# A graph kernel's first gather stage: basis product per group of sixteen tiles, its sums added one group later

### What is the reference?

```python
# N=6250 nodes, E=100000 edges sorted by dst, D=128, 32 relations, 8 bases
W_rel = einsum('rb,bdf->rdf', w_comp, weight)
agg = segment_sum(h[src] * norm, etype * N + dst)      # per relation and node
node_repr = einsum('rnd,rdf->nf', agg.reshape(32, N, 128), W_rel)
node_repr = node_repr + h_bias + h @ loop_weight
x = layernorm(x + relu(node_repr))
# second layer: gathers of x, two batch norms over edges, fc1, segment mean, residual, layer norm
```

### What does the change do?

One basis product covers the sixteen tiles of a group in one PSUM bank and is issued in the group after, between that group's first two and last two chunks. VectorE adds all sixteen sums of a group during the next one. The last group has its product in two halves, and both halves' additions stand behind the loop. The copies (`zs`) have two whole groups of room for that, and the coefficient lookup goes to bank 7, beside the loop product, and is scaled after the loop product is added.

```diff
--- before.py
+++ after.py
@@ -179,7 +179,7 @@
         xT = sb("xT", [P, 2, WPB * D])
         bst = sb("bst", [P, 2, WPB * D])
 
-        BIG_N = 15 * 1024
+        BIG_N = 18 * 1024
         BIG = sb("BIG", [P, BIG_N])
         at = [0]
 
@@ -207,7 +207,7 @@
         at[0] = 0
         coef = part(NC * TPC * TPR * B).rearrange("p (t k) -> p t k", k=B)
         soh = part(2 * TPP * ZW).rearrange("p (s t k n) -> p s t k n", s=2, t=TPP, k=B)
-        zs = part(2 * TPP * ZW).rearrange("p (s t k n) -> p s t k n", s=2, t=TPP, k=B)
+        zs = part(2 * TPG * ZW).rearrange("p (s t k n) -> p s t k n", s=2, t=TPG, k=B)
         sohx = part(ZW).rearrange("p (k n) -> p k n", k=B)
         zsx = part(ZW).rearrange("p (k n) -> p k n", k=B)
         gx = part(D)
@@ -716,7 +716,7 @@
                 take(pe, rel_oh_ready)
                 for b in range(TPR):
                     for a in range(3):
-                        mm = pe.matmul(PS[:, 4, 2 * P + b * TPC * B:2 * P + (b + 1) * TPC * B], rel_oh[:, b * TILE:(b + 1) * TILE],
+                        mm = pe.matmul(PS[:, 7, 2 * P + b * TPC * B:2 * P + (b + 1) * TPC * B], rel_oh[:, b * TILE:(b + 1) * TILE],
                                        wbd_p[:, a, :], start=(a == 0), stop=(a == 2), skip_group_check=True)
                 return mm
             pe.wait_ge(wT_done, 1)
@@ -737,12 +737,13 @@
                                        soh[:, p, TPC * c + q, :, :].rearrange("p k n -> p (k n)"), start=True, stop=True)
                     mm.then_inc(z_ready, 1)
 
-            def basis_product(p, coef_too):
+            def basis_product(h, half=None):
+
+                tiles = slice(0, TPG) if half is None else slice(TPP * half, TPP * (half + 1))
+                bank = 4 + (1 - h if half == 1 else h)
                 take(pe, seg_free)
-                if coef_too:
-                    look_up_coef()
                 for b in range(B):
-                    mm = pe.matmul(PS[:, 4 + p, 0:TPP * TWIN], basis[:, b, :], zs[:, p, :, b, :],
+                    mm = pe.matmul(PS[:, bank, tiles.start * TWIN:tiles.stop * TWIN], basis[:, b, :], zs[:, h, tiles, b, :],
                                    start=(b == 0), stop=(b == B - 1), skip_group_check=True)
                 mm.then_inc(seg_ready, 1)
 
@@ -766,23 +767,25 @@
                         tile_windows(pe, g, tile, whole_group)
                     scaled_sums(h, use, 0)
                     if not (isinstance(g, int) and g == 0):
-                        basis_product(1, False)
+                        basis_product(1 - h)
                     reached(pe, "pe", x_in[h], 16 * (use + 1))
                     take(pe, loop_done)
                     pe.transpose(PS[:, 7, 0:P], xn[:, h, 0:D], ident[:, :]).then_inc(xwT_ps, 1)
                     if last(g, NG):
                         scaled_sums(h, use, 1, (0,))
                         take(pe, z_copied)
-                        basis_product(0, False)
+                        basis_product(h, 0)
                     else:
                         scaled_sums(h, use, 1)
-                        basis_product(0, h == 0)
                     take(pe, xwT_ready)
-                    pe.matmul(PS[:, 7, P:2 * P], loop_s[:, :], XT[:, bass.ds(g * TNODES, TNODES)], start=True, stop=True).then_inc(loop_ps, 1)
+                    mm = pe.matmul(PS[:, 7, P:2 * P], loop_s[:, :], XT[:, bass.ds(g * TNODES, TNODES)], start=True, stop=True, skip_group_check=True)
+                    if h == 0 and not last(g, NG):
+                        mm = look_up_coef()
+                    mm.then_inc(loop_ps, 1)
                 by_pairs(pe, NG, one)
                 scaled_sums((NG - 1) % 2, NG // 2, 1, (1,), copied=False)
                 take(pe, z_copied, 2)
-                basis_product(1, False)
+                basis_product((NG - 1) % 2, 1)
             by_width(pe, widest_tile(pe), add_messages)
 
 
@@ -970,12 +973,12 @@
 
             def copy_z(g, h, use):
                 for k in range(CPG):
-                    p, c = k // 2, k % 2
+                    c = k % 2
                     take(act, z_ready)
                     act.sem_inc(g_free, 1)
                     if c == 1:
                         act.sem_inc(soh_free, 1)
-                    act.activation(zs[:, p, TPC * c:TPC * (c + 1), :, :].rearrange("p (a q) k n -> p a (q k n)", a=2),
+                    act.activation(zs[:, h, TPC * k:TPC * (k + 1), :, :].rearrange("p (a q) k n -> p a (q k n)", a=2),
                                    PS[:, 2 * c:2 * c + 2, 0:2 * ZW], ACT.Copy).then_inc(z_copied, 1)
                     if k == 2:
                         take(act, xwT_ps)
@@ -1225,7 +1228,7 @@
                 tiles = bass.ds(c * TPC * TPR, TPC * TPR)
                 nrm = normT[:, tiles].rearrange("p (q b o) -> p q b o", q=TPC, o=1).to_broadcast([P, TPC, TPR, B])
                 step(dve.tensor_tensor(coef[:, tiles, :].rearrange("p (q b) k -> p q b k", q=TPC),
-                                       PS[:, 4, 2 * P:2 * P + TPC * TPR * B].rearrange("p (b q k) -> p q b k", b=TPR, q=TPC),
+                                       PS[:, 7, 2 * P:2 * P + TPC * TPR * B].rearrange("p (b q k) -> p q b k", b=TPR, q=TPC),
                                        nrm, ALU.mult))
             one_hot_types()
             take(dve, coef_ps)
@@ -1249,10 +1252,10 @@
                 if j == TPP - 1:
                     ins.then_inc(soh_ready, 1)
 
-            def add_tile(at, p, t):
+            def add_tile(at, bank, t):
                 acc = ACC[:, bass.ds(at, TWIN)]
                 take(dve, added)
-                dve.tensor_tensor(acc, acc, PS[:, 4 + p, t * TWIN:(t + 1) * TWIN], ALU.add).then_inc(added, 1)
+                dve.tensor_tensor(acc, acc, PS[:, bank, t * TWIN:(t + 1) * TWIN], ALU.add).then_inc(added, 1)
 
             def add_messages(wide_tiles):
                 def tile(g, h):
@@ -1277,24 +1280,22 @@
                     return one
 
                 def half(g, h, use, p):
-                    first = isinstance(g, int) and g == 0 and p == 0
-                    before = TPG * g - TPP if p == 0 else TPG * g
+                    first = isinstance(g, int) and g == 0
                     more = not last(g, NG)
                     if more and h == 0 and p == 0:
                         one_hot_types()
                     if not first:
-                        starts = firsts_of(dve, before, TPP)
-                        take(dve, seg_ready)
-                        if more and h == 0 and p == 1:
-                            scale_coef(use + 1)
+                        starts = firsts_of(dve, TPG * g - TPG + TPP * p, TPP)
+                        if p == 0:
+                            take(dve, seg_ready)
                     if more:
                         take(dve, soh_free)
                     for j in range(TPP):
                         if not first:
-                            add_tile(starts[j], 1 - p, j)
+                            add_tile(starts[j], 4 + 1 - h, TPP * p + j)
                         if more:
                             scaled_hot(g + 1, p, j)
-                    if not first:
+                    if not first and p == 1:
                         take(dve, added)
                         dve.sem_inc(added, 1)
                         dve.sem_inc(seg_free, 1)
@@ -1305,20 +1306,21 @@
                     half(g, h, use, 0)
                     half(g, h, use, 1)
                     acc = ACC[:, bass.ds(g * TNODES, TNODES)]
-                    if last(g, NG):
-                        last_starts.extend(firsts_of(dve, TPG * NG - TPP, TPP))
                     take(dve, loop_ps)
                     take(dve, added)
                     dve.scalar_tensor_tensor(out=acc, in0=PS[:, 7, P:2 * P], scalar=bn_in[:, 4:5], in1=acc,
                                              op0=ALU.add, op1=ALU.add).then_inc(added, 1)
                     take(dve, added)
                     dve.sem_inc(added, 1)
+                    if h == 0 and not last(g, NG):
+                        scale_coef(use + 1)
                     dve.sem_inc(loop_done, 1)
-                last_starts = []
                 by_pairs(dve, NG, one)
-                take(dve, seg_ready)
-                for t in range(TPP):
-                    add_tile(last_starts[t], 1, t)
+                for p in range(2):
+                    starts = firsts_of(dve, TPG * (NG - 1) + TPP * p, TPP)
+                    take(dve, seg_ready)
+                    for j in range(TPP):
+                        add_tile(starts[j], 4 + (NG - 1 + p) % 2, TPP * p + j)
 
             for p in range(2):
                 for j in range(TPP):
@@ -1334,7 +1336,6 @@
             dve.sem_inc(added, 1)
             by_width(dve, widest_tile(dve), add_messages)
             take(dve, added)
-            take(dve, seg_free)
 
             dve.sem_inc(a_free, 2)
             dve.sem_inc(dig_free, 2)
```

### What did one profiled run look like?

One profiled execution on the slowest core, in us unless ns is written; L12 is line 12 of the kernel. 1 busy time (PEld: TensorE's weight loads), 2 busy tenths in 40 slices (PEclk: granted clock), 3 DMA queues, 4 the chain that ended last, 5 costly groups with the idle time before them and its releaser, 6 DMA issues. The chain is left out here.

```text
span 2636.4 us, 42972 instructions
## 1 busy us (share of the span) xinstructions
PE 1910.0 (72%) x10210; PEld 1424.2 (54%) x10211; DVE 1349.9 (51%) x3581; ACT 632.8 (24%) x1031; POOL 1595.1 (61%) x1718
## 2 busy tenths in 40 slices
PE   4776767776767676666666666666666998999995
PEld 4766666666666666332232222322222334999994
DVE  5443443444344343654444444444444777777775
ACT  3211111111111115311111111111111665444443
POOL 6777777777777771777777777777777000910003
PEclk9888888888888889655555555555555999999998
DMA  4222222222222222543333334333333787344442
GB/s 105 72 72 64 72 63 72 71 64 72 72 63 72 67 54 57 172 129 115 113 116 127 113 111 130 114 111 123 120 113 106 271 285 240 114 151 149 143 143 65
DMA packets 131548, 295.72 MB, mean 112 GB/s; under 512 B 35837, under 2 KB 78354, under 8 KB 119200
## 3 DMA queue, kind: packets, MB, share of 16 engines
q1 hardware_dynamic: 73200, 140.32, 16.7%
q0 software_dynamic: 50176, 102.86, 15.2%
q10 hardware_dynamic: 8112, 51.91, 4.8%
HBM read 231.77 MB, written 63.18 MB: 112 GB/s over the span
## 5 line engine op out<-in xcount | busy, mean ns | idle before, releaser
L655 POOL DMA_INDIRECT G<-btab,srcT x784 | 741.5, 946 | 297.8 <-issue 181.2
L641 POOL DMA_INDIRECT G<-in_x,srcT x784 | 747.7, 954 | 246.8 <-issue 180.5
L736 PE MATMUL PS<-BIG,G 128*128 128x192 f32 x1568 | 354.3, 378 | 278.1 <-PEq L56 276.7
L736 PEld LDWEIGHTS PS<-BIG,G 128*128 128x128 f32 x1568 | 296.3, 218 | 310.8 <-issue 310.2
L848 PE MATMUL PS<-ident,G 128*128 128x128 f32 x784 | 213.2, 427 | 339.2 <-PEq L56 339.2
L1398 DVE TENSOR_SCALAR ohT<-PS,node_col 80x512 bf16<-80x512 f32 x196 | 146.4, 747 | 496.2 <-DVEq L56 496.2
L978 ACT ACTIVATE BIG<-PS 128x768 f32<-128x768 f32 x196 | 159.0, 811 | 793.6 <-ACTq L56 789.4
L848 PEld LDWEIGHTS PS<-ident,G 128*128 128x128 f32 x784 | 140.5, 217 | 358.9 <-issue 358.9
L1246 DVE SCALAR_TENSOR_TENSOR BIG<-PS,dst0T,BIG 128x192 f32<-128x192 f32 x784 | 323.3, 415 | 10.0 <-issue 5.1
L745 PE MATMUL PS<-BIG 128*128 128x192 f32 x1568 | 327.1, 370 | 1.4 <-PEq L56 1.4
L1046 ACT ACTIVATE BIG<-PS 128x512 f32<-128x512 f32 x196 | 117.0, 597 | 847.0 <-ACTq L56 847.0
(11 more groups left out here) (177 smaller groups left out, 1859.0 us busy)
## 6 DMA issues: line engine op xcount, KB each, us to landing
spill<-BIG ACTq DMA_DIRECT2D x49, 1024.0 KB
BIG<-spill SPq DMA_DIRECT2D x94, 512.0 KB, 5.3
BIG<-spill SPq DMA_DIRECT2D x47, 1024.0 KB, 4.9
G<-in_x,srcT POOLq DMA_INDIRECT x784
G<-btab,srcT POOLq DMA_INDIRECT x784
typ_i<-in_edge_type SPq DMA_DIRECT2D x97, 128.0 KB
BIG<-atab SPq DMA_DIRECT2D x196, 60.0 KB, 1.8
atab<-BIG SPq DMA_DIRECT2D x12, 384.0 KB, 2.8
```

Of the source, the lines that this page charges most:

```text
L641: nc.gpsimd.indirect_dma_start(out=G[:, g % 2, t, :], out_offset=None, in_=x, in_offset=bass.IndirectOffsetOnAxis(ap=srcT[:, TPG * g + t:T ...
L655: nc.gpsimd.indirect_dma_start(out=G[:, g % 2, t, :], out_offset=None, in_=btab[:, :], in_offset=bass.IndirectOffsetOnAxis(ap=srcT[:, TPG ...
L736: mm = pe.matmul(PS[:, 2 * c + q // 2, (q % 2) * ZW:(q % 2 + 1) * ZW], G[:, h, TPC * k + q, :], soh[:, p, TPC * c + q, :, :].rearrange("p ...
```

### What were the times without the change?

| | before |
|---|---|
| median of three runs, us | 2636.98 |
| all runs, us | 2635.33 to 2637.2 |
| profiled execution, its own time, us | 2638.18 |
| its span, us | 2636.4 |
| mean granted TensorE clock | 0.758 |
| busy: TensorE / VectorE / ScalarE / GpSimd, us | 1910.0 / 1349.9 / 632.8 / 1595.1 |

### Faster or slower?

New time over old: 1.0017, so close to no change.

The changed kernel takes 2642.55 us (median of 31 runs, 2638.24 to 2646.98), and the kernel before, timed beside it, 2637.64 (median of 31 runs). The ratio is 1.0017, 95% interval 1.0012 to 1.0023. The kernel is slower by 4.9 us between the medians, or by 4.5 us (3.2 to 6.1) by the ratio. One of the 31 runs of the kernel before took 4711.8 us and the others 2634.65 to 2642.16; the ratio is of fast runs, which leaves that one out. The profiled execution took 2644.37 us, its span is 2642.5 us and its mean granted clock 0.744 (0.758 before).

The account below looks back on a forecast made before the run. The prediction took GpSimd's gather issue, one each 1.25 us, to set the stage's pace, with only the stage's end on the path: 2637 + 5 = 2642 us. It predicted 2641.8 us, 8 times in 10 between 2637.0 and 2645.5.

Parts of the forecast that it names:

- The pace of the groups: First gather stage, 48 groups: GpSimd issues a gather each 1.25 us, 20 us a group, no buffer late; nothing gained.
- What TensorE saves: Product in the groups: sixteen 384-column instructions replace 32 of 192; at most a tenth of 102.3 us back, into a wait.
- The end of the stage: Last group: VectorE's four runs of eight additions end near 1014 to 1015; residual starts some 5 us later.
- The likeliest of the three outcomes: Whole kernel: time within 0.2% (5.3 us) of before, chance 0.55; slower had 0.38, faster 0.07.
- That it stays: After the first gather stage: tables and second gather wait for the residual, so its 5 us delay stays in the time.
- The way to the other side: Table stage and after: fewer, longer products keep TensorE's clock higher, giving back 5 us and 5 more: 2632 us; faster 0.07.

Follow-up runs that it names:

- the changed kernel's second trace: The changed kernel itself, unaltered, run again beside the old stage with the new last group: 2640.15 us, ratio to the kernel before 1.0025 (1.0015 to 1.0036).

### Why was the prediction right?

The main cause is the new order of the last group of the first gather stage. VectorE has to make 32 additions there, where it had 24, and it begins them 1.4 us after the last gather's issue, where it began 1.1 us before it, because they wait for a product of sixteen tiles and not of eight. The residual that follows starts 17.9 us after that gather's issue, not 13.7, and the next stage waits for it. With the new order in the last group alone, and the 48 groups before as they were, the kernel was 1.0017 times the old one (1.0008 to 1.0026), the ratio of the whole change (1.0017, 1.0012 to 1.0023). With the change left in all groups, but the last group's big product issued one chunk earlier, 1.0006 were left (0.9997 to 1.0015).

Of the 4.2 us, 2.5 are the later beginning. The other 1.7 are eight more additions with their gap, 3.8 us, less some 2.1 us of waits that fell away. That the beginning weighs more than the count was also seen with three quarters of the big product left out: all 32 additions were made, begun 2.3 us before the last gather's issue, and the residual started 14.2 us after it.

**The pace of the groups.** The prediction held that GpSimd's issue of gathers, one each 1.25 us, sets the pace, and that no buffer is late. That was right: first to last gather took 985.5 us before and 986.0 us after, and 984.9 us with three quarters of the product left out. Each gather is reported as 0.95 us, and by that GpSimd has a quarter of its time free (227.1 of 300 us busy). But the starts stayed 1.25 us apart in all three traces, also where TensorE was busy 45 us less in 300, so no run shows that this free time can be used.

**What TensorE saves.** The prediction gave the fewer, longer instructions at most a tenth of the product's 102.3 us in 300, into a wait. The product came to 94.1 us, 8% less. The prediction did not see that the sums beside it would slow from 107.5 to 118.8 us, so that TensorE is busier than before in that stretch (218.5 against 209.7 us). The pace of the gathers did not change by it, for the same reason that a gain would have been worth nothing.

**The end of the stage.** The prediction added up one chain, VectorE's: the sixteen-tile product done near 997.4, four runs of eight additions of 12.4 us, three gaps of 1.0 to 1.3 and 0.7 for the loop product's addition. These terms give 1013.5 to 1014.4; it wrote 1014 to 1015 for VectorE's end and 5 us of delay for the residual. Measured: the product ended at 998.11 and the first addition started 0.35 us later; the runs took 12.2 us; the gaps were 0.68, 1.26 and 0.79, and the loop product's addition with its wait took 0.9. VectorE ended at 1014.25 and the residual started at 1014.97, 4.97 us later than before.

The mechanism held, but that the number came out so close is in part luck. The product started 1.24 us later than the forecast took over from the trace before: 0.8 because the last gathers came that much later, which is no part of the end of the stage, and 0.4 because the sums ahead of it took longer (2.90 us at a granted clock of 0.50, and 2.53 us at 0.58 before). It was then shorter than foretold (5.54 us, some 6.1 by the sum), and so were the gaps. The delay of the last group alone is 4.2 us, not 5. The likeliest of the three outcomes, within 0.2%, came true, though the interval of the ratio reaches past it, to 1.0023.

What the sum left out is a second chain of nearly the same length. TensorE does the last group's product for the third and fourth chunk behind the big one, and in both traces of the changed kernel that product ended some 0.35 us before VectorE had its third run of additions done. Had VectorE been free, its last run could have started only 0.8 us earlier. By this estimate from the rows, TensorE's chain alone would have made 3.4 of the 4.2 us, so how the loss divides between the two engines is not settled, and leaving out eight additions (1.0011, 1.0002 to 1.0020) did not settle it.

**That it stays.** The prediction held that the delay stays in the time. With 24 more additions put into the kernel before at that place, the residual started 8.2 us later and the time rose by 9.5 us (6.1 to 12.9), though in that trace the next stage's first gather was only 6.4 us later.

**The way to the other side** was a higher clock in the table stage and behind it, from fewer and longer products. It did not come, and no run shows the 10 us that the prediction gave to it. Over the span the granted clock fell from 0.758 to 0.744, and the fall is in the first gather stage (0.86 to 0.80 from 300 to 600 us, 0.86 to 0.84 from 600 to 900). Behind it the two kernels agree: 0.50 and 0.50 from 1300 to 1900 us, 0.97 and 0.98 from 2200 to 2400, 0.95 and 0.95 from there to the end.

The two profiled executions differ by more than the medians, 6.1 us of span: 0.8 us before the last gather, 4.2 in the last group, 0.7 less between the residual and the next stage's first gather, and 1.8 behind that. All but the 4.2 are differences of the size that runs of one kernel show among themselves (2638.24 to 2646.98 us for the changed one), and were not traced further.

### What carries over to other kernels?

Where one engine's issue sets the pace of a loop and the others wait for it, as here, work taken off another is worth nothing inside it, and the change is priced at the ends: what does the last round leave undone that it used to have done, and when can that begin? Putting off a step makes that pile grow by what was put off. Here it was eight additions, small dependent instructions of 0.41 us each for 0.18 us of work, behind a product of 5.54 us where it had been 3.49. A peeled last round can have its own order: with its big product one chunk earlier the ratio was 1.0006 in place of 1.0017. And two engines can have chains of nearly the same length there, so shortening one alone gains only the difference.

### What did the runs show of the hardware that was not expected?

TensorE's sums, which no run touched, became slower when other work of TensorE was regrouped, and slower again when most of it was left out. The busy times of the kernel before from 300 to 600 us (busy and count of PE, PEld, DVE, ACT, POOL; granted clock; DMA share; GB/s):

```profile
300.00:600.00 300.00, 209.71 (x1169) 198.16 (x1168) 127.00 (x510) 50.91 (x75) 227.07 (x240) 0.86 0.27 70
```

and of the changed kernel:

```profile
300.00:600.00 300.00, 218.47 (x931) 166.65 (x931) 125.47 (x500) 50.25 (x74) 227.13 (x240) 0.80 0.26 68
```

The granted clock went from 0.86 to 0.80 with the product in one piece, and to 0.76 with a quarter of it (the changed kernel's second trace has 0.81). In the last group of the changed kernel, eight instructions of the sums took 2.90 us at a granted clock of 0.50, from 989.87 us on after an idle time of 3.41 us, and 1.47 us at 1.00, from 998.05 us on right behind other work. Why one product a group, in place of two, leaves the sums more often at the lower clock was not tried by itself; with a quarter of the product left, and so more idle time (126.8 us in 300 where it was 81.2), the sums were slower still, 132.4 us. After the same idle time the rows show two lengths: it was 1.38 us before the last product, which then took 2.84 us at a granted clock of 1.00 in the kernel before and 4.25 us at 0.66 with the big product issued early. What decides between them no run here shows. In the groups it does not change the pace of the gathers, but at the end of the stage the last product takes 2.84 us at a granted clock of 1.00, or 4.25 to 4.48 at 0.66 to 0.62.

Additions also have a price apart from their work of 0.18 us. Eight with freshly loaded addresses start 0.41 us apart. Where 24 more were added with the same addresses, the first ones still start 0.41 us apart, and from 1007.48 us on the last 25 fill 8.4 us, 0.34 each. The trace has one register instruction of VectorE's sequencer for each of the 784 regular additions, the last at 1007.4 us, and none for the added ones. That the addresses make the difference was not tried by itself.
